# Removing the 53 products of a matrix of ones from TensorE in a two-layer vision tower

## The edit

The table `WARM` is emptied, so `claim` issues no product of ones anywhere. Waits, banks and the order of all other work stay.

```diff
-WARM = {
-    ("cv", 1): 4, ("xTm", 0): 11, ("xT0", 2): 2, ("xT1", 0): 2, ("xT1", 2): 9, ("yT1", 1): 5, ("yT1", 2): 11,
-    ("fg", 1): 2, ("fT", 2): 7,
-}
+WARM = {}
```

## The program it belongs to

```python
def reference(x, ...):
    h = _L0_tok_ref(x, ...)       # 14x14 patch convolution, 6x6 patches; attention in windows of 9,
                                  # one class query over the 4 windows; 5 tokens of 256 per image
    h = h + _L0_attn_ref(_layernorm(h), w_attn, w_proj)       # 16 heads, causal, quantised weights
    h = h + _L0_ffn_ref(_layernorm(h), router, experts_...)   # 8 experts, 2 of them used, and a shared one
    h = h + _L1_attn_ref(_layernorm(h), Wq, Wk, Wv, Wo)       # 16 heads, causal, rotary positions
    h = h + _L1_ffn_ref(_layernorm(h), w_gate, w_up, w_down)  # 256 -> 1024 -> 256, quantised
    return h                                                  # (64, 5, 256)
```

## The kernel as it stood

| | |
|---|---|
| time, median of 3 runs | 209.65 us (209.6 to 210.06) |
| the profiled execution: its own time, its span | 210.05 us, 208.1 us |
| granted TensorE clock, whole span | 1.00 |
| busy: PE, DVE, ACT, POOL | 187.7, 128.9, 107.2, 69.1 us |
| L434, the products of ones: records, busy, mean of one | 106, 14.7 us, 291 ns |
| first products of the convolution (L456): start, 8 records | 4.98 us, 1.97 us |
| 88 records of the same kind of product from 10.79 us on | 9.83 us |
| PE pieces of the chain behind 200.74 us (L733, L417, L733, L417) | 0.45, 1.10, 0.40, 1.05 us |

### Profiler output for the unedited kernel

How to read it: one execution, slowest core, us unless ns; L and a number is a source line. 1 busy time by engine, 2 the same in 40 slices (tenths; PEclk the granted TensorE clock), 3 DMA queues, 4 the chain that set the end, 5 groups by cost and what they waited for, 6 DMA issues and landing times.

```text
span 208.1 us, 3205 instructions
## 1 busy us (share of the span) xinstructions
PE 187.7 (90%) x1061; PEld 109.9 (53%) x1061; DVE 128.9 (62%) x332; ACT 107.2 (51%) x239; POOL 69.1 (33%) x142
## 2 busy tenths in 40 slices
PE   0999899999999989998788899999999999688873
PEld 0665565554544545533645456735557545475562
DVE  0000266568745897576895678838856856887961
ACT  0000413914557537655129788777766548137852
POOL 1000199857710335300104301325341356306400
PEclk9999999999999999999999999999999999999999
DMA  6999999000000069900000000000000000000001
GB/s 193 426 395 246 393 400 396 19 2 5 0 0 2 0 222 424 403 13 0 0 0 3 2 0 2 0 3 0 0 0 0 3 2 0 0 3 0 0 25 38
DMA packets 5406, 18.82 MB, mean 90 GB/s; under 512 B 816, under 2 KB 2368, under 8 KB 4160
## 3 DMA queue, kind: packets, MB, share of 16 engines
q1 hardware_dynamic: 4432, 17.85, 23.0%
q10 hardware_dynamic: 960, 0.78, 1.3%
HBM read 18.31 MB, written 0.33 MB: 90 GB/s over the span
## 4 chain that ended last, share of the span: by engine, by line
PE 65%; DVE 13%; DMA 8%; ACT 4%; POOL 3%; issue 3%; SPq 1%; DVEq 0%; POOLq 0%; ACTq 0%
PE bank L417 54%; DMA x_sb<-in_xk 8%; PE bank L422 4%; PE bank L456 3%; SPq L378 1%; PE bank L667 1%; DVE stats L1154 1%; DVE prod L1224 1%; ACT pe L769 1%; DVE hmx L1449 1%; DVE prod L1204 1%; DVE sc L1205 1%; PE bank L434 1%; ACT kvb L769 1%; POOL rstd L1055 1%
## 5 line engine op out<-in xcount | busy, mean ns | idle before, releaser
L417 PE MATMUL bank<-tw,lnT 128*128 128x512 f32 x72 | 33.9, 595 | 0.0
L456 PE MATMUL bank<-cw_sb,x_sb 128*64 128x256 f32 (+1 forms) x180 | 22.5, 401 | 5.7 <-DMA x_sb<-in_xk 5.7
L417 PE MATMUL bank<-gu_sb,pe 128*128 128x512 f32 (+1 forms) x80 | 24.8, 499 | 0.6 <-ACT pe L769 0.6
L1154 DVE BATCH_NORM_STATS2 stats<-pe 128x6 f32<-128x256 f32 x18 | 7.4, 412 | 28.3 <-ACT pe L769 28.3
L1055 POOL TENSOR_TENSOR rstd<-veps,nhalf 128x1 f32<-128x1 f32 (+1 forms) x35 | 22.4, 639 | 2.9
L1054 POOL TENSOR_SCALAR veps<-mv 128x1 f32<-128x1 f32 (+1 forms) x35 | 9.5, 272 | 41.4 <-DVE mv L1155 41.2
L417 PE MATMUL bank<-cw_sb,x_sb 128*64 128x256 f32 (+1 forms) x180 | 21.3, 382 | 0.3 <-ACT pe L769 0.3
L783 ACT ACTIVATE lnT<-bank,fc 128x128 f32<-128x128 f32 x36 | 14.4, 456 | 10.8 <-PE bank L422 9.4
L456 PEld LDWEIGHTS bank<-cw_sb,x_sb 128*64 128x64 f32 (+1 forms) x180 | 12.8, 144 | 13.3 <-issue 6.4
L769 ACT ACTIVATE kvb<-bank 128x512 f32<-128x512 f32 (+1 forms) x23 | 13.0, 572 | 10.5 <-PE bank L417 10.5
L417 PEld LDWEIGHTS bank<-tw,lnT 128*128 128x128 f32 x72 | 12.7, 190 | 9.7 <-issue 9.5
(11 more groups left out here) (212 smaller groups left out, 338.1 us busy)
## 6 DMA issues: line engine op xcount, KB each, us to landing
x_sb<-in_xk SPq DMA_DIRECT2D x3, 1152.0 KB, 11.2
gu_sb<-in_moe_gu SPq DMA_DIRECT2D x2, 1024.0 KB, 16.1
x_sb<-in_moe_d SPq DMA_DIRECT2D x1, 1280.0 KB, 7.8
tw<-in_tokw SPq DMA_DIRECT2D x2, 512.0 KB, 20.0
tw<-in_tokw SPq DMA_DIRECT2D x1, 1024.0 KB, 22.5
x_sb<-in_ffg SPq DMA_DIRECT2D x1, 1024.0 KB, 5.1
x_sb<-in_ffu SPq DMA_DIRECT2D x1, 1024.0 KB, 9.8
x_sb<-in_ffd SPq DMA_DIRECT2D x1, 1024.0 KB, 11.8
```

Of the source, the lines that this page charges most:

```text
L417: return te.matmul(o, l, r, start=(c == 0), stop=(c == n - 1))
L456: last = te.matmul(bank[b][v * NB:(v + 1) * NB, cols], xs[0:r, c, v, t, 0, :], cw_sb[0:r, c, :], start=(c == 0 and t % 2 == 0), stop=(c == ...
L1154: link(ve.bn_stats(stats[0:r, i, :], src))
```

## Expected

Bounds: TensorE through most of the middle, input arrival at the start, short hand-overs between engines in the last 30 us. Sum: 209.65 - 1.5 + 2 + 2.9 + 0.5, about 213.5 us; range 209.5 to 217.0 us.

## Measured

Slower: a run takes 1.7% more time than it did.

Without the 53 products the kernel took 213.13 us (median of 4 runs, 212.38 to 214.11), against 209.62 us before on the same chip: 1.0166 times as long, with a 95% interval of 1.011 to 1.0222. It is slower by 3.5 us. The profiled execution took 212.38 us, its span was 210.5 us against 208.1 us.

A forecast was written before the change was run, and what follows sets the result against it.

The forecast's parts named there:

- -1.5: Ahead of the last blocks: seven products of ones, 1.83 us on the chain, go; about 1.5 us less, VectorE then setting the pace.
- +2: Router's block: after idling from 100.12 to 103.48 us TensorE runs at half pace for some 4 us, costing about 2 us.
- +2.9: Last 30 us: TensorE falls to half pace and the chain's pieces of 1.53 and 1.40 us double, 2.9 us more.
- +0.5 us: Last four pieces of the chain, 3.0 us: some would double at half pace; 0.5 us counted, the pace there being most doubtful.
- The convolution gains nothing: Convolution: products of ones delay the products, but the input's last chunk comes later still, after 0.71 us of idle time.
- two named pieces: Last 30 us: the chain's pieces of 1.53 and 1.40 us, forecast to double at half pace, 2.9 us more.
- The term for a low clock: Last four pieces of the chain: 0.5 us more, for TensorE staying at half pace through much of the last 30 us.
- The strongest way to the other side: Whole kernel: no gap much over 3 us, pace never falls, only 1.83 us go; about 208.1 us. Faster by over 0.2%: 0.14.
- The two pairs of products between the layers: Between first attention and second layer: no term of their own; the forecast said only that most products of ones fill waits.

## Looking back

### Why the prediction was right on the whole, and where it missed

The forecast was 213.5 us, slower; it took 213.13 us. **The main cause is TensorE's clock.** With the products gone the granted clock drops from 1.00 to 0.50 around the router's block, from 102.5 to 109.3 us, and twice in the second attention, from 181 to 187.8 and from 191.2 to 194.6 us. TensorE's work there, which lies on the chain that ends last, takes up to twice as long: 2.47 us more in the router's block (4.12 us of products became 6.63 us) and 1.87 us more in the second attention, in the profile. Putting the eleven products back ahead of the router's block brought the clock there back to 1.00 and its first four records from 3.75 to 1.96 us; leaving out nothing but the products of the second attention cost 3.0 us (209.94 to 212.95 us).

The mechanism was the one forecast, but that the number came within 0.4 us is in part luck. In the profile the forecast's four terms, -1.5, +2, +2.9 and +0.5 us, came to -1.50, +2.47, +1.87 and 0 us, and 0.4 us less from the other parts, most of it because the convolution ended earlier: 2.4 us where 3.9 us were forecast. The median of the four executions lies 1.1 us above what the profile explains, and for that no cause is shown.

Point by point:

- *The products of ones fill idle time, and only the last seven lie on the chain; without them about 1.5 us less.* Right, and to the size: with these seven alone left out the stretch from the second-last to the last sum of VectorE went from 6.89 to 5.39 us and the kernel from 209.94 to 208.27 us. The reason given for 1.5 us in place of 1.83 us, that VectorE's work then sets the pace, is not what the chain shows: TensorE's next four records took 0.67 us in place of 0.45 us, at a granted clock of 1.00.
- *The convolution gains nothing, since the input arrives later.* Right that TensorE still waited for the last chunk, 0.59 us against 0.71 us before. But its products ended at 23.57 us against 24.14 us, and in two other traces without the four products of ones TensorE did not wait for that chunk at all and ended at 23.55 and 23.05 us. As the first chunk's arrival shifts by as much from execution to execution, whether the convolution gains some tenths is open.
- *Idle from 100.1 to 103.5 us, TensorE falls to half pace, for about 2 us.* Right. In the profile it was 2.47 us, and with that group alone left out 1.92 us in the profile and 1.6 us by medians.
- *In the last 30 us it falls to half pace, and two pieces of the chain double, 2.9 us.* Right in kind, too large for this kernel. Of the two named pieces (1.53 and 1.40 us), one went to 2.15 us and the other left the chain, and two attention projections that the forecast had not counted lengthened instead, one of them from 1.06 to 1.64 us. In all the profile shows 1.87 us in place of 2.9 us; between 187.8 and 191.2 us the clock had come back, so the second piece was slow only in part. With the 27 products of the second attention alone left out the clock stayed low throughout, and the two named pieces went from 1.53 to 2.54 us and from 1.40 to 2.48 us; that kernel took 3.0 us more by medians and 2.0 us more in its profile.
- *The pace stays low for much of the last 30 us, 0.5 us more among the last four pieces.* Wrong. The granted clock was 0.92 from 194 to 198 us and 1.00 from 198 us on, and two of the four pieces had their old durations (1.10 and 1.05 us). The clock rose at about 194.6 us, when TensorE had been at work almost without a gap since 190.87 us. The other two pieces took 0.67 and 0.45 us in place of 0.45 and 0.40 us, but they did so too, at a granted clock of 1.00, when only the last seven products were left out; this is part of the 1.50 us above. The term for a low clock was nil.
- *The strongest way to the other side: no gap is long enough and the pace never falls, 208.1 us.* It did not happen in any of the four executions (granted clock 0.936 to 0.96). This way tied the fall to a gap of over 3 us, and that was too narrow. In the second attention the clock fell behind gaps of 2.73 and 2.66 us. It also fell behind a gap of 2.24 us (five products ahead of the router's block), and, with only the router's eleven products in place, behind waits of 0.64 and 1.17 us in a row.
- *The two pairs of products between the layers cost and bring nothing.* This step was silent in the forecast, and it failed. With them and the four of the convolution left out, the median rose from 209.42 to 211.11 us, and the granted clock was down in seven of ten executions; that it fell between the layers is inferred from the one trace in which it did, with only the router's eleven products in place. In the profile of the whole change the clock happened to stay up there.

The single parts do not add up exactly: by medians the router's group costs 1.6 us, the second attention 3.0 us, the small groups 1.7 us, and the last group brings 1.7 us, in all 4.6 us; the whole change cost 3.5 us, measured at another time and with 4 executions. What share of the 1.1 us is chance and what is that the falls influence one another stays open.

### What to carry to other kernels

A product that nothing reads is not waste when it keeps TensorE's clock up ahead of work that TensorE bounds: judge each group by what follows it (here 11 products in a wait of 3.4 us save 1.6 us by medians and 1.9 to 2.5 us in the profiles) and not by its busy time. The same product on the chain, ahead of a stretch in which the clock would hold anyway, is pure loss: leaving out only the last seven is the one variant here that beat the kernel before, by 1.7 us. When a kernel's times fall into heaps, look at the granted clock of every execution before comparing medians.

### What the runs showed of the hardware that was not expected

- The fall of the clock is partly chance. Behind the same two waits between the layers (0.64 or 0.65 us, then 1.17 or 1.18 us) it fell in one trace and stayed up in two others. Without the four products of the convolution and the two pairs between the layers, three of ten executions of one kernel kept a granted clock of 0.997 to 1.0, and seven had 0.989 to 0.992 and took some 2 us longer. The Trainium skill, "TensorE: Matmul & The Clock Gate", section "What's actually happening", calls the number of slow products at the start of a kernel variable from run to run; these runs show the like in the middle of one.
- Where the fall comes against the work sets its price. In two traces with the same gap of 3.44 us ahead of the router's block the clock was low for as long, but it fell 0.5 us ahead of the block's transposes in one and 1.6 us ahead of them in the other; the stretch up to the next activation by ScalarE lengthened by 2.47 and by 1.92 us.
- The granted clock in the profile is not to be trusted at the very start. The windows of the kernel before give 1.00 for 5 to 9 us, while eight records of the product of ones took 2.08 us there (260 ns each) and 22 of them took 2.62 us later (119 ns each):

```profile
5.00:9.00 4.00, 4.00 (x18) 2.69 (x20) 0.00 (x0) 0.00 (x0) 0.00 (x0) 1.00 1.04 422
```

- The kernel before, always at a granted clock of 0.996 or more, still took from 208.88 to 211.87 us in 38 executions on two chips. One source of such a spread shows in the trace of the kernel without the last seven products: at granted clock 1.00 it took 210.66 us, against a median of 208.27 us. The products of its last chunk of input started at 23.45 us, in the kernel before at 21.33 us, and the second-last sum of VectorE was shifted by 2.20 us. Arrival of the input accounts for nearly all of it.
